# A fused attention and FFN layer: one turning matmul fewer in 14 units, a projection product in halves, and a longer bank-by-bank close

**Trace summary.** How to read it: one execution, slowest core, us unless ns; L and a number is a source line. 1 busy time by engine, 2 the same in 40 slices (tenths; PEclk the granted TensorE clock), 3 DMA queues, 4 the chain that set the end, 5 groups by cost and what they waited for, 6 DMA issues and landing times.

```text
span 1621.7 us, 24446 instructions; the slowest of 8 cores (1608.9 to 1621.7 us)
## 1 busy us (share of the span) xinstructions
PE 1571.9 (97%) x7374; PEld 727.9 (45%) x7520; DVE 1030.7 (64%) x1684; ACT 480.1 (30%) x787; POOL 214.1 (13%) x391
## 2 busy tenths in 40 slices
PE   4999999989999999999999999999999999999998
PEld 2444444544444444444444444444444444444443
DVE  4577886877565765876658778786757970251222
ACT  2667673410133333333333333333331110100111
POOL 3211111301111111101101011001011112211110
PEclk9999999999999999999999999999999999999999
DMA  9888868499999999999999988987969999979994
GB/s 219 184 148 157 198 144 163 88 173 177 192 164 179 171 165 170 175 178 155 177 171 166 184 179 157 164 164 140 171 123 280 206 168 155 150 199 271 253 307 146
DMA packets 115646, 289.07 MB, mean 178 GB/s; under 512 B 18064, under 2 KB 32400, under 8 KB 109376
## 3 DMA queue, kind: packets, MB, share of 16 engines
q0 software_dynamic: 55472, 192.99, 68.7%
q1 hardware_dynamic: 55440, 93.46, 21.1%
q10 hardware_dynamic: 4608, 1.05, 0.3%
HBM read 386.22 MB, written 51.74 MB: 270 GB/s over the span
## 4 chain that ended last, share of the span: by engine, by line
PE 88%; DMA 6%; DVE 3%; issue 2%; ACT 1%; POOL 0%; DVEq 0%; SPq 0%; ACTq 0%; POOLq 0%
PE p L1098 47%; PE p L1120 23%; PE p L860 6%; PE p L998 5%; DMA BC<-RD 2%; PE p L1061 2%; PE p L876 1%; DMA RD<-NM 1%; DMA W<-WO 1%; DMA W<-WKQ 1%; DVE BN L1373 1%; DMA XT<-XATT 1%; DVE NM L1429 1%; PE p L897 1%; PE pt L843 0%
## 5 line engine op out<-in xcount | busy, mean ns | idle before, releaser
L1098 PE MATMUL p<-XNTF,W 128*128 128x512 bf16 x2007 | 464.7, 379 | 2.2
L1120 PE MATMUL p<-W,DT 128*128 128x512 bf16 x1756 | 385.4, 379 | 1.9
L1098 PEld LDWEIGHTS p<-XNTF,W 128*128 128x128 bf16 x2048 | 200.4, 98 | 241.6
L1120 PEld LDWEIGHTS p<-W,DT 128*128 128x128 bf16 x1792 | 175.3, 98 | 211.4 <-issue 0.2
L1098 PE MATMUL p<-XS,W 128*128 128x512 bf16 x1003 | 234.9, 379 | 1.1
L860 PE MATMUL p<-XNTA,W 128*128 128x512 bf16 x768 | 176.9, 384 | 2.0 <-ACT XNTA L1200 1.4
L723 POOL DMA_DIRECT2D W<-W x128 | 67.5, 528 | 659.2 <-PE p L1098 582.9
L1098 PEld LDWEIGHTS p<-XS,W 128*128 128x128 bf16 x1024 | 100.2, 98 | 120.8
L1690 DVE TENSOR_TENSOR SNX<-SNX,p 128x512 f32<-128x512 f32 x64 | 44.0, 688 | 130.1 <-PE p L1098 127.6
L1716 DVE TENSOR_TENSOR DT<-DT 128x1024 bf16<-128x1024 bf16 x160 | 110.5, 691 | 16.6 <-ACT DT L1286 6.5
L860 PEld LDWEIGHTS p<-XNTA,W 128*128 128x128 bf16 x768 | 75.1, 99 | 91.8 <-issue 7.5
(11 more groups left out here) (138 smaller groups left out, 1640.5 us busy)
## 6 DMA issues: line engine op xcount, KB each, us to landing
W<-W POOLq DMA_DIRECT2D x128, 512.0 KB, 9.9
W<-TD POOLq DMA_DIRECT2D x64, 512.0 KB, 9.2
PB<-W2U POOLq DMA_DIRECT2D x28, 1024.0 KB, 16.2
TD<-PB SPq DMA_DIRECT2D x28, 1024.0 KB, 19.7
W<-W2U POOLq DMA_DIRECT2D x48, 512.0 KB, 8.2
W<-WKQ POOLq DMA_DIRECT2D x24, 512.0 KB, 9.6
BC<-RD SPq DMA_DIRECT2D x48, 256.0 KB, 6.9
W<-WO POOLq DMA_DIRECT2D x16, 512.0 KB, 8.8
```

The costliest lines, as they stand in the source:

```text
L1098: ins = t.matmul(P[b][:, :], w, x_part(p, k), start=(k == 0 and p in (A11B11, S1T1)), stop=(k == 7), skip_group_check=True)
L1120: return t.matmul(P[DB[b]][:, :], stationary(r, kp, b // 2), w, start=(kp == 0 and r in (P5, P1, P2)), stop=(kp == 31), skip_group_check=True)
```

**Timings so far.**

| what | value |
|---|---|
| median time | 1625.31 us |
| the profiled execution | 1623.27 us, span 1621.7 us on core 0 (cores: 1608.9 to 1621.7) |
| TensorE busy | 1571.9 us, 97% |
| VectorE / ScalarE busy | 1030.7 us, 64% / 480.1 us, 30% |
| granted TensorE clock, mean | 0.997 to 0.999 of full |
| TensorE waits for the sums of weights in the projection | 4.1 us, one wait |
| first of the last eight tiles | activation starts 1608.45, addition ends 1610.51 |
| last of them | activation starts 1614.50, addition ends 1618.91 |

**Task.**

```python
xn = layernorm(x)                                   # x: (4, 2048, 2048)
q, k, v = xn @ Wq.T + bq, xn @ Wk.T + bk, xn @ Wv.T + bv   # 16 q heads, 8 k/v heads of 128
q = q * cos + rotate_half(q) * sin                  # the same for k
def features(z):                                    # R: (64, 128)
    p = (z / max(norm(z), 1e-6)) @ R.T
    return concat([sin(p), cos(p)]) / sqrt(128)
kv  = einsum('bhsf,bhsd->bsfd', features(k), v)     # per token, over heads
s   = einsum('bhsf,bsfd->bhsd', features(q), kv) -> (b, s, 2048) @ Wo.T + bo
hid = fwht(silu(xn @ W1.T) * (xn @ W3.T))           # 8192 wide
out = x + s * silu(hid @ W2.T)
```

**Patch.** For the first 14 units the sin products are written with their halves of 64 partitions swapped, VectorE adds them to the cos products, and one matmul turns the sum. The second and third pair of projection weights are loaded alternately, their first halves are summed first, and the product S2T2 goes over its four banks with the first four k steps, then again with the last four. In the last pass of the down projection the bank-by-bank close has eight steps instead of four.

```diff
+NSUM = 14
-WO_SLOTS = (0, 1, 2, 3, 4, 5, 6, 7, 0, 1, 4, 5, 6, 7, 2, 3)
-WO_TILES = ((0, 0), (0, 1), (0, 2), (0, 3), (2, 0), (2, 1), (2, 2), (2, 3),
+WO_SLOTS = (0, 1, 2, 3, 4, 6, 5, 7, 0, 1, 4, 5, 6, 7, 2, 3)
+WO_TILES = ((0, 0), (0, 1), (0, 2), (0, 3), (2, 0), (2, 2), (2, 1), (2, 3),
...
+    def wo_raw(cb, p, i):
+
+        if cb == 0 and p in (S3T3, S4B22):
+            return N_WO + 4 + (p == S4B22) + 2 * i
+        return WO_RAW[cb, p] + i
...
     def wo_sum(cb, k, i):
+        if cb == 0 and k < 3:
+            return 2 * i + k
         return 8 * cb + 2 * {1: 0, 2: 1, 3: 2, 4: 3}[k] + i + 1
...
+            if u < NSUM:
+                t.matmul(P[6 + u % 2][:, :], RT[:, :], QC[u % 2][:, :], start=True, stop=True).then_inc(s_u, 1)
+                return
             t.matmul(P[6 + u % 2][:, :], RT[:, :], QC[u % 2][:, :], start=True, stop=False)
             t.matmul(P[6 + u % 2][:, :], RTS[:, :], QS[u % 2][:, :], start=False, stop=True).then_inc(s_u, 1)
...
-                t.wait_ge(s_ws, 4)
-                t.wait_ge(s_wt, wo_sum(cb, 2, 1))
+                if cb == 0:
+                    t.wait_ge(s_ws, 2)
+                    t.wait_ge(s_wt, wo_sum(0, 2, 0))
+                else:
+                    t.wait_ge(s_wt, wo_sum(1, 2, 1))
...
+                if cb == 0 and p == S2T2 and tt == 0 and k == 4:
+                    t.wait_ge(s_ws, 4)
+                    t.wait_ge(s_wt, wo_sum(0, 2, 1))
...
-                if cb == 1 or p not in (A, B):
+                if cb == 0 and p == S2T2:
+                    for ks in (range(4), range(4, 8)):
+                        for tt in range(4):
+                            wo_product(0, p, tt, ks)
+                elif cb == 1 or p not in (A, B):
...
-            for kp in range(8 if r == P5 else 0, 28):
+            joint = 28 if r < P4 else 24
+            for kp in range(8 if r == P5 else 0, joint):
...
-            for kp in range(28, 32):
+            for kp in range(joint, 32):
                 ready(r, kp)
             for b in range(8):
-                for kp in range(28, 32):
+                for kp in range(joint, 32):
...
-            v.tensor_tensor(QC[u % 2][:, :], QB[u % 3][:, :], COS[:, c * 512:c * 512 + 512], op=ALU.mult)
+            v.tensor_tensor(QC[u % 2][:, :], QB[u % 3][:, :], COS[:, c * 512:c * 512 + 512], op=ALU.mult
+                            ).then_inc(s_qm, 1)
...
+            if u < NSUM:
+                for lo in (0, 64):
+                    v.tensor_tensor(QS[u % 2][64 - lo:128 - lo, :], QB[u % 3][lo:lo + 64, :],
+                                    SIN[lo:lo + 64, c * 512:c * 512 + 512], op=ALU.mult).then_inc(s_qm, 1)
+                return
...
+        def rope_sum(u):
+            v.wait_ge(s_qm, 3 * u + 3)
+            v.tensor_tensor(QC[u % 2][:, :], QC[u % 2][:, :], QS[u % 2][:, :], op=ALU.add).then_inc(s_qs, 1)
...
+            if 0 <= u < NSUM:
+                rope_sum(u)
...
         row_sum(1, 0)
         row_sum(2, 0)
-        for i in range(2):
-            wo_weight_sum(0, 1, i)
+        wo_weight_sum(0, 1, 0)
+        wo_weight_sum(0, 2, 0)
         row_sum(1, 1)
         row_sum(2, 1)
-        for i in range(2):
-            wo_weight_sum(0, 2, i)
+        wo_weight_sum(0, 1, 1)
+        wo_weight_sum(0, 2, 1)
```

More of the change, by code:

```diff
@@ L236, in build_program @@
     s_nm, s_rn, s_hi = sem("s_nm"), sem("s_rn"), sem("s_hi")
-    s_qs, s_u, s_ue = sem("s_qs"), sem("s_u"), sem("s_ue")
+    s_qm, s_qs, s_u, s_ue = sem("s_qm"), sem("s_qs"), sem("s_u"), sem("s_ue")
     s_p, s_t, s_r, s_sin = sem("s_p"), sem("s_t"), sem("s_r"), sem("s_sin")
@@ L429, in build_program @@
                     WO_OUT.append((cb, p, tt))
-    WO_RAW = {(0, A11B11): N_WO, (0, A12B21): N_WO + 2, (0, S3T3): N_WO + 4, (0, S4B22): N_WO + 6,
+    WO_RAW = {(0, A11B11): N_WO, (0, A12B21): N_WO + 2,
               (1, A11B11): N_WO + 8, (1, S3T3): N_WO + 10, (1, S4B22): N_WO + 12, (1, A12B21): N_WO + 14}
     WO_KEPT = {1: X1, 2: X2, 3: X3}
+    def wo_raw(cb, p, i):
+        if cb == 0 and p in (S3T3, S4B22):
+            return N_WO + 4 + (p == S4B22) + 2 * i
+        return WO_RAW[cb, p] + i
     def wo_bank(cb, p, tt):
@@ L996, in wo_product @@
                 if tt == 0 and k % 4 == 0 and p in (A11B11, A12B21, S4B22):
-                    t.wait_ge(*w_landed(WO_RAW[cb, p] + k // 4))
+                    t.wait_ge(*w_landed(wo_raw(cb, p, k // 4)))
                 ins = t.matmul(P[wo_bank(cb, p, tt)][:, :], wo_rows(p, k, tt), wo_weights(cb, p, k),
@@ L1180, in tensor_program @@
                     ins.then_inc(s_dq, 1)
-            for kp in range(28, 32):
+            for kp in range(joint, 32):
                 ready(r, kp)
             for b in range(8):
-                for kp in range(28, 32):
+                for kp in range(joint, 32):
                     ins = down(r, kp, b)
-                    if b == 7 and kp == 29:
+                    if b == 7 and kp % 2 == 1 and kp < 31:
                         ins.then_inc(s_dq, 1)
@@ L1555, in wo_weight_sum @@
             if k == 1:
-                v.wait_ge(*w_landed(WO_RAW[cb, A11B11] + i))
-                v.wait_ge(*w_landed(WO_RAW[cb, S3T3] + i))
+                v.wait_ge(*w_landed(wo_raw(cb, A11B11, i)))
+                v.wait_ge(*w_landed(wo_raw(cb, S3T3, i)))
                 if cb == 1:
@@ L1561, in wo_weight_sum @@
             elif k == 2:
-                v.wait_ge(*w_landed(WO_RAW[cb, S4B22] + i))
+                v.wait_ge(*w_landed(wo_raw(cb, S4B22, i)))
                 v.wait_ge(s_wt, wo_sum(cb, 1, i))
@@ L1570, in wo_weight_sum @@
             else:
-                v.wait_ge(*w_landed(WO_RAW[cb, A12B21] + i))
+                v.wait_ge(*w_landed(wo_raw(cb, A12B21, i)))
                 v.wait_ge(s_wp, WO_MADE[cb, A12B21, 3])
```

**After the run.** New time over old: 0.9965, so close to no change.

The changed kernel took 1619.85 us (median of 10 runs) against 1627.11 us for the kernel before, measured beside it; the ratio is 0.9965, interval 0.9952 to 0.9979. That is 5.7 us less, 3.4 to 7.8 us. The ratio and its interval are of the runs in the faster of two states alone (one run of each kernel, at over 1910 us, was in the slower one), while the two medians are of all ten runs. The forecast was 3.2 us less. In the profiled executions the slowest core went from 1621.7 to 1616.2 us, the mean of the eight cores from 1614.7 to 1611.1.

What follows compares the result with a forecast made beforehand. The prediction took TensorE to bound the kernel almost everywhere (97% busy). Its terms, -1.4 for rope, +0.6 for projection and -2.35 for the end, summed to about -3.2 us: 1622.1 us, range 1618.8 to 1625.6.

Steps and rivals of the forecast that it cites:

- Rope: Opening units: fourteen lose one matmul each, 3.0 us together; unit 5's load, about 0.95 us later, leaves 1.4 us net.
- Projection: Output projection: the 4.14 us wait before S2T2 goes, S3T3 waits and runs slowly instead; 0.6 us lost taken.
- Close: End of the down projection: eight closing matmuls per bank leave VectorE no backlog; a gain of 2.35 us.

**Why the forecast was right in direction, and which of its terms were off.**

The kernel became faster, by 5.7 us (3.4 to 7.8) where 3.2 was forecast. The main cause is the rope part: one matmul instead of two turns each of the first 14 units. With it, the time from the first projection to unit 16 is 67.5 us on the mean of four kernels, without it 70.4, and the whole change with only this part switched off ran at 0.9994 (0.9984 to 1.0005) of the kernel before, against 0.9965 with it. The second cause is the longer close, which takes the end, from the last weight load on, from 7.75 to 5.55 us. The projection part works against both by its stage; by the time alone this is not shown, as the change without it ran at 0.9976 (0.9958 to 0.9994), not below the 0.9965 with it.

- **Rope, forecast 1.4 us gained: mis-sized.** Fourteen matmuls of 0.216 us are 3.0 us, and 2.9 us came. The step that failed is that unit 5's weights would land as much later as they are issued, start unit 5 about 0.95 us later on all cores and swallow the saving of the three turns ahead of it. They are issued later, by 1.4 us on the mean of the cores (12.3 us after the first projection in the four kernels with the rope part, 10.9 in the four without), since VectorE's statistics release them, and the turn of unit 0 ahead of those now has two products of half height and a sum. But they landed no later: at 22.5 us with the rope part and 23.2 without. Unit 5 started 22.9 us after the first projection with the rope part and 23.6 without, 0.7 us earlier, which is the saving of three turns. The loads of units 2, 3 and 4 are still in flight at the first projection; the load of unit 4, issued 4.46 us before it in both kernels, took 21 to 22 us to land. A transfer that waits for others does not move with its own issue; that the others set the landing is argued from this and was not tried. TensorE's waits for the weights of the opening are 0.67 us per core on the mean of the four kernels with the rope part and 0.60 on that of the four without. On core 0, from which the forecast was read, it seems to have come true in the changed kernel: the wait for that load grew from 0.55 to 1.28 us, and unit 5 started at 55.66 us instead of 54.64. That was chance: in the three other kernels with the rope part the same core had the load 22.6 to 22.7 us after the first projection, against 23.4 in the kernel before and 24.1 in the changed one.
- **Projection, forecast between 0.9 us gained and 0.8 lost, 0.6 lost taken: right in mechanism, the loss too small.** The wait of 4.1 us ahead of the product S2T2 went, and one of 4.4 us came ahead of S3T3, the next product on the same banks, as foreseen. Before S3T3 may write, VectorE must read S2T2 out of a bank into a kept sum, and after the last weight has landed it still works off four output tiles, two weight sums and two row sums before the first of these. The slow matmuls moved along: the granted clock of S3T3 is 0.81 and its 32 matmuls take 8.75 us. Its matmuls start 0.43 us apart at first, the 1.2 GHz level, and 0.216 us apart later, the 2.4 GHz level. The Trainium skill, page "TensorE: Matmul & The Clock Gate", section "Wait — 56ns, not 53.3ns?", gives 426.7 and 215.7 ns for 512 columns at the two levels; the trace agrees. On the mean of the cores the stage from the value products to S1T1 takes 38.7 us without the halves and 39.8 with them, 1.1 us lost. On the cores with the long waits the mean loss is 1.0 us, on the others 1.5. The others lose more because on four cores of the kernel before, which the forecast did not read, TensorE waited only 1.3 to 1.6 us ahead of S2T2 and 0.7 to 1.1 ahead of S3T3, and no slow matmuls followed (core 1: granted clock 1.00); with the change the four best placed cores wait 2.6 us ahead of S3T3 and take 8.4 to 8.75 us for it, against 7.07. Moving the four output tiles behind the kept sums cut the wait from 4.4 to 2.0 us, the stage from 40.1 to 36.1 and the time to 0.9949 (0.9936 to 0.9962): wait and stage show that VectorE's order makes the wait.
- **Close, forecast 2.35 us gained: right.** A tile alone was to take 2.06 us after its activation starts, and the last one took 2.06. With the close as the only change the end is 2.35 us shorter, and the passes ahead of it take 387.08 us as before. In the whole change it is 2.2 us shorter, as the last store lands later in the kernels with the rope part.
- **The sum.** 2.9 + 2.2 - 1.1 is 4.0 us, within the measured interval but below its middle. The parts alone gave 0.9989, 1.0008 and 0.9991, a product of 0.9988, with intervals of up to 0.14% each side. The rope part gave 1.5 us more than forecast and the projection 0.5 less, so the two errors offset each other in part. The rest, 1.7 us of the 5.7, is not attributed. Measured beside the changed kernel, the kernel before took 1627.1 us; measured beside the experiments it took 1623.9 and 1624.0, so the rest may lie in that base, which was not tried. Also, the time is that of the slowest of eight cores, and the stages from unit 16 to the end of the value products differ by up to 2.6 us between executions of kernels that are alike there.

**What to carry to other kernels.**

When a wait is removed, follow the engine that caused it to its next product that somebody needs: if its queue starts at the same event as before, the wait comes back one product later, and the order of that queue is the thing to change. A later issue is not by itself a later landing, as the load that was issued 1.4 us later and landed 0.7 us earlier shows; look at what is in flight before adding the delay to a sum. And a stage read on the slowest core must be read on the others as well, since the cores differ in the very waits that a change removes.

**What was not expected of the hardware.**

- A product of half height costs VectorE as much as one of full height: two of 64 partitions by 512 took 0.87 us together, one of 128 by 512 took 0.42.
- A short wait does not always cost the clock: with the projection part alone core 1 ran S3T3 in 7.07 us after a wait of 2.6 us, while in the whole change it took 8.73 us after the same wait. Of the twelve waits of 2.6 us in the three kernels with the halves and the old order, nine were followed by slow matmuls and three not. With the changed order four cores still waited 2.0 us; three of them ran S3T3 at full pace, and one, which had also waited 1.0 us ahead of the second half of S2T2, took 8.75 us.
- A packet of instructions stands beside the last store in every kernel with the rope part, and there the store landed later: with the rope part alone 3.02 us after its issue against 2.37 before, which is the whole of the longer end (8.40 against 7.75 us). A change at the start of a kernel can show at its end; that the packet is the cause was not tried.
